# Another order of the work inside a step: depthwise halves, ScalarE's finishing passes and the row shifts of a two-layer convolution kernel

## The chip, the core and the metric

The kernel is one program on one NeuronCore of a Trainium2 chip, written directly for the five engines: TensorE (PE) multiplies, VectorE (DVE), ScalarE (ACT) and GpSimd (POOL) work on elements, and SyncE (SP) issues most transfers. Each engine runs its own list in order and waits for the others on semaphores. The metric is the device time of one execution in microseconds (us), as the median of several.

## What is computed

The input `x` has 8 images of 32 channels of 192x192, in float32. Two layers follow, each with a group norm `_gn` ahead and a residual sum behind:

```python
def _L0_conv_ref(x, w_off, b_off, w_dcn, b_dcn):
    off = (sigmoid(conv2d(x, w_off, b_off, 1, 1)) - 0.5) * 2.0      # 64 channels: x and y offsets in (-1, 1)
    ...
    sampled = v00*(1-wy)*(1-wx) + v01*(1-wy)*wx + v10*wy*(1-wx) + v11*wy*wx   # bilinear, at the offset place
    return conv2d(sampled.reshape(b, c, h, w), w_dcn, b_dcn, 1, 1)

def _L1_conv_ref(x, w1, b1, w2, b2):
    pooled = x.mean(axis=(2, 3))
    kernels = (relu(pooled @ w1 + b1) @ w2 + b2).reshape(b, 32, 3, 3)
    ...                                                              # depthwise 3x3 with these taps per image and channel
x = x + _L0_conv_ref(_gn(x), ...)
x = x + _L1_conv_ref(_gn(x), ...)
```

So there are three convolutions: that of the offsets (32 to 64 channels), that of the sampled image (32 to 32), and a depthwise one whose taps come from the mean of its own input.

## The kernel before

Partitions hold 4 rows x 32 channels. An image is cut into 12 chunks of 16 rows; there are 96 chunks in all (`TOTAL`), and every engine runs a loop over steps `i` = 0 to 114. Chunk `i` is at its first stage in step `i`, at the sampled convolution in step `i - 3` (`DCN_STEP`), and at the depthwise convolution in step `i - 19` (`DW_STEP`), since the taps need the whole image's sums. So steps 0 to 18 have no depthwise work, steps 19 to 95 have all three convolutions, and steps 96 to 114 empty the pipeline. `o` is the step's number within its image (0 to 11).

What a step does, and where:

- TensorE: `offsets(i, 0)` and `offsets(i, 1)` (L357, into `z`, 24 instructions each, weights 64 columns wide, so two run side by side); `deform(i-3, 0)` and `deform(i-3, 1)` (L397, into `dc`, 24 each, weights 32 columns wide, four side by side; more in the last chunk of an image, L401 to L406); `depthwise(i-19, 0)` and `(…, 1)` (L427, into `dw`, 8 each, 64 columns). In some steps small products for the statistics and taps follow (`sm`; L479 are the taps, at `o` = 5; `y_bias` at `o` = 7). The two depthwise halves share the one PSUM bank `dw`: a half can only start when ScalarE has emptied the one before (`o_done`). Only for the last image are two other banks used.
- ScalarE: `x_sums` (statistics of the next image from tiles `st`, L579 and L582, steps `o` = 1 to 8), `finish(i-19, 0)` (L571: `dw` to the output tile `ot`), `offset(i, 0)` (L536, `z` to `du`) and `side` (L543, mask `mu`), `y_square(i-4)` (L590, reads what VectorE's `evacuate(i-4)` wrote), `size` (L550), `offset(i, 1)`, `side`, `size` (the same to `dv` and `mv`), `finish(i-19, 1)`, and `sides(i+1)` (L557: the shifted copy `nb` of the next chunk).
- VectorE: `sample(i)` (L703 waits for `mu` and `nb`, L710 for `mv`, then interpolation up to `sr` at L731), then `evacuate(i-3)` (L743, `dc` plus the residual into `yr`, twice).
- SyncE issues: `store(i-20)` (L325), `y_shift` (L311 to L320, `yr` shifted by half the partitions into `yh`, for the depthwise convolution), `s_shift(i-1)` (L292 on, `sr` into `sh`, waits for `sample(i-1)`), `x_load(i+2)`, `st_load`, `residual(i-3)`. `y_shift` runs two steps ahead of the depthwise convolution that reads it, or one step ahead for the first chunk of an image.
- GpSimd: padding, the weights scaled by the statistics, and `pivot` (at `o` = 0), on which the first `x_sums` of an image waits.

`s_dmas(n)` says how many transfers `s_shift(n)` makes; `ring` sums this into the value that TensorE (before `deform`) and VectorE (before it overwrites `sr`) wait for. `s_shift` makes three transfers at the chunks 0, 3, 6 and 9 of an image and two at the others.

Of the kernel before, what the change touches and what calls it, by code (L numbers as in the profile page):

```python
# [66 lines left out]


def s_dmas(n):
    return 2 + (n % CHUNKS % SS == 0)  # L70


def r_dmas(n):
# [38 lines left out]
def block_kernel(nc, x, planes, w_off, b_off, w_dcn, b_dcn, w1, b1, w2, b2, consts, xr, out):  # L112
    with ExitStack() as ctx:
# [116 lines left out]
        def wait(eng, s, value):  # L230
            if value > 0:
                eng.wait_ge(s, value)
# [20 lines left out]
        def _(sp):  # L253
# [23 lines left out]
            def residual(n):  # L277
                b, j = divmod(n, CHUNKS)
                k = y_at(n)
                wait(sp, dw_mm, Q * (n - YS + 1))  # L280
                if n >= YS:
                    sp.wait_ge(y_sh[(n - YS) % HS], ring(n - YS, HS, h_dmas))
                sp.dma_start(yr[:, k:k + NB], xr[b, j]).then_inc(r_in[n % YS], 16)
# [18 lines left out]
            def y_shift(n):  # L302
                b, j = divmod(n, CHUNKS)
                k, h, done = y_at(n), h_at(n), y_sh[n % HS]
                lo, hi = slice(0, P // 2), slice(P // 2, P)
                if j == 0:
                    sp.wait_ge(y_row, y_rows(b + 1))
                    wait(sp, e_in, EDGES * 16 * (b - 1))
                    sp.dma_start(yf[hi, b % 2], yr[lo, k]).then_inc(f_in[b % 2], 16)
                wait(sp, dw_mm, Q * (n - HS + 1))  # L310
                sp.dma_start(yh[lo, h:h + NB], yr[hi, k:k + NB]).then_inc(done, 16)  # L311
                if j == CHUNKS - 1:
                    sp.wait_ge(f_in[b % 2], 16 * (b // 2 + 1))
                    sp.dma_start(yh[hi, h:h + NB - 1], yr[lo, k + 1:k + NB]).then_inc(done, 16)
                    sp.dma_start(yh[hi, h + NB - 1], yf[hi, b % 2]).then_inc(done, 16)
                elif n % YS == YS - 1:
                    sp.dma_start(yh[hi, h:h + NB - 1], yr[lo, k + 1:k + NB]).then_inc(done, 16)
                    sp.dma_start(yh[hi, h + NB - 1], yr[lo, 0]).then_inc(done, 16)
                else:
                    sp.dma_start(yh[hi, h:h + NB], yr[lo, k + 1:k + NB + 1]).then_inc(done, 16)  # L320
# [11 lines left out]
            for i in range(STEPS + 1):  # L332
                b, o = divmod(i, CHUNKS)
                if 0 <= i - DW_STEP - 1:
                    store(i - DW_STEP - 1)
                for n in (i - DW_STEP + 1, i - DW_STEP + 2):
                    if 0 <= n < TOTAL and (n % CHUNKS == 0) == (n == i - DW_STEP + 1):
                        y_shift(n)
                if 0 <= i - 1 < TOTAL:
                    s_shift(i - 1)  # L340
                if i + 2 < TOTAL:
                    x_load(i + 2)
                if b + 1 < B and o < STILES:
                    st_load(b + 1, o)
                if 0 <= i - DCN_STEP < TOTAL:
                    residual(i - DCN_STEP)
            for s in range(2):
                sp.wait_ge(o_out[s], 16 * TOTAL // 2)

        @block.tensor  # L350
        def _(pe):
# [9 lines left out]
            def offsets(n, i):  # L361
                b, j = divmod(n, CHUNKS)
                v = xv[n % XS]
                if i == 0:
                    pe.wait_ge(x_in[n % XS], ring(n, XS, x_dmas))
                    pe.wait_ge(pads, pads_set(n))
                    if j == 0:
                        pe.wait_ge(wo_ok, b + 1)
                wait(pe, z_read, 2 * (n - 1) + i + 1)
                for h in range(2):  # L370
                    k = slice(HALF * h, HALF * h + HALF)
                    last = conv(z[:, i, h, 0:HALF * W], wos[b % 2][:, i], v[:, ABOVE, k, :], v[:, BELOW, k, :])
                last.then_inc(off_mm, 1)
# [36 lines left out]
            def depthwise(n, q):  # L410
                b, j = divmod(n, CHUNKS)
                if q == 0:
                    if j == 0:
                        pe.wait_ge(wy_ok, b + 1)
                    pe.wait_ge(y_sh[n % HS], ring(n, HS, h_dmas))
                    if j == CHUNKS - 1:
                        pe.wait_ge(e_in, 16 * EDGES * (b + 1))
                if last_image(n):
                    if n == TOTAL - CHUNKS:
                        pe.wait_ge(y_done, Q * TOTAL)  # L420
                    pe.wait_ge(o_done, Q * n + q - 1)
                else:
                    wait(pe, o_done, Q * n + q)
                acc, k, h = dw_bank(n, q), y_at(n), h_at(n)
                for t in range(2):
                    for m, view in zip(halves, (yr[:, k:k + NB, q], yh[:, h:h + NB, q])):
                        last = nc.tensor.matmul(acc[m], wy[b % 2][:, q, t], view[:, :, t:t + OW],  # L427
                                                start=t == 0, stop=t == 1)
                last.then_inc(dw_mm, 1)
# [68 lines left out]
            for i in range(STEPS):  # L498
                b, o = divmod(i, CHUNKS)
                c, d = i - DW_STEP, i - DCN_STEP  # L500
                if 0 < b <= B and o == 7:
                    y_bias(b - 1)
                if c >= 0:
                    depthwise(c, 0)
                if i < TOTAL:
                    offsets(i, 0)
                    offsets(i, 1)
                if c >= 0:
                    depthwise(c, 1)
                if 0 <= d < TOTAL:  # L510
                    deform(d, 0)
                if 0 < b <= B and o == 5:
                    taps(b - 1)
                if 0 <= d < TOTAL:
                    deform(d, 1)
                if 0 < b <= B and o == 3:
                    y_means(b - 1)
                if 0 < b <= B and o == 4:
                    hidden(b - 1)
                if b + 1 < B:  # L520
                    if o == 9:
                        x_mean(b + 1)
                    if o == 10:
                        x_var(b + 1)
                    if o == 11:
                        x_biases(b + 1)

        @block.scalar
        def _(act):
# [83 lines left out]
            def read(what, b, dst, src, func=ACT.Identity, **kw):  # L613
                act.wait_ge(small, SMALL[what, b] + 1)
                nc.scalar.activation(dst, src, func, **kw).then_inc(small_rd, 1)
# [36 lines left out]
            for i in range(STEPS):  # L652
                b, o = divmod(i, CHUNKS)
                c, e = i - DW_STEP, i - DCN_STEP - 1
                if b + 1 < B and 0 < o <= STILES:
                    x_sums(b + 1, o - 1)
                    if o == STILES:
                        x_totals(b + 1)
                if 0 < b <= B and o == 4:
                    read("ym", b - 1, mvy[:], sm[:, C_YM:C_YM + 2])  # L660
                if 0 < b <= B and o == 5:
                    hidden_read(b - 1)
                if 0 < b <= B and o == 6:
                    read("tap", b - 1, tapr[:], sm[:, C_TAP:C_TAP + TAPS])
                if b + 1 < B and o == 10:
                    read("xm", b + 1, mx[(b + 1) % 2][:], sm[:, C_XM:C_XM + 1])
                if b + 1 < B and o == 11:
                    read("xv", b + 1, vx[:], sm[:, C_XV:C_XV + 1])
                if 0 < b < B and o == 0:
                    off_bias(b)  # L670
                if 0 < b <= B and o == 7:
                    wait(act, o_done, Q * CHUNKS * (b - 1))
                    read("wb", b - 1, wb[:], sm[:, C_WB:C_WB + Q], bias=mvy[:, 0:1])
                    act.wait_ge(small_rd, SMALL["wb", b - 1] + 1)
                if c >= 0:
                    finish(c, 0)
                if i < TOTAL:
                    offset(i, 0)
                    side(i, 0)
                if 0 <= e < TOTAL:  # L680
                    y_square(e)
                if 0 < b <= B and o == 3:
                    y_totals(b - 1)
                if i < TOTAL:
                    size(i, 0)
                    offset(i, 1)
                    side(i, 1)
                    size(i, 1)
                if c >= 0:
                    finish(c, 1)  # L690
                if i + 1 < TOTAL:
                    sides(i + 1)

        @block.vector
        def _(dve):
# [332 lines left out]
```

## Time and profile before

| | |
|---|---|
| median of 3 runs | 1600.87 us (1599.84 to 1601.72) |
| profiled execution: time, span of its instructions | 1599.84 us, 1598.0 us |
| TensorE busy (matmuls) | 1509.8 us, 94% |
| VectorE busy | 1362.4 us, 85% |
| ScalarE busy | 1054.3 us, 66% |
| GpSimd busy | 357.6 us, 22% |
| hardware DMA queue | 304.42 MB, 61.8% of 16 engines |
| the chain that ended last | PE 65%, DVE 17%, ACT 7%, DMA 5%, waiting to issue 4% |

The shares are means over a start, a long middle and a drain with different limits. The ends of matmuls are modelled in such a profile, their starts are recorded; so periods are best read from start to start.

### The profile page before, as it was taken

To read this page: it belongs to the slowest core of one execution; us is meant where nothing else is said; L and a number is where in the kernel's file an instruction comes from. 1 tells how busy PE (TensorE), PEld (TensorE's weight loads), DVE (VectorE), ACT (ScalarE), POOL (GpSimd) and SP (SyncE) were. 2 spreads that over 40 slices of the span, in tenths; PEclk is the share of its full clock that TensorE was granted. 3 is DMA by queue.
4 is the path that set the end of the run, shared out by engine and by line. 5 is a ranking of instruction groups with operands and counts; after the bars stand their busy time and mean duration, and the time that the engine had idled before them with its cause. 6 is when DMAs were issued, how large, how long until landed. Compare 5 with 4: busy or idle time off the path is not lost.

```text
span 1598.0 us, 29952 instructions
## 1 busy us (share of the span) xinstructions
PE 1509.8 (94%) x12048; PEld 660.1 (41%) x12048; DVE 1362.4 (85%) x1264; ACT 1054.3 (66%) x1594; POOL 357.6 (22%) x382
## 2 busy tenths in 40 slices
PE   3778888999999999999999999999999999999888
PEld 1333334444444444444444444444444444444343
DVE  3999999999998998989989998899999999899800
ACT  4667566675777667775677757876687765655423
POOL 3000421205031230405121051302404041410010
PEclk9899999999999999999999999999999999999999
DMA  7365454765767567675667757676576665656446
GB/s 247 109 193 154 125 162 151 218 193 173 234 192 251 177 190 238 200 229 159 220 203 224 219 156 241 193 235 189 179 250 202 210 189 161 199 163 199 121 129 226
DMA packets 225274, 307.78 MB, mean 193 GB/s; under 512 B 16656, under 2 KB 167552, under 8 KB 225136
## 3 DMA queue, kind: packets, MB, share of 16 engines
q1 hardware_dynamic: 223632, 304.42, 61.8%
q8 instruction: 95, 1.56, 0.4%
q0 software_dynamic: 1504, 1.45, 0.3%
q14 instruction: 43, 0.35, 0.1%
HBM read 190.18 MB, written 38.14 MB: 143 GB/s over the span
## 4 chain that ended last, share of the span: by engine, by line
PE 65%; DVE 17%; ACT 7%; DMA 5%; issue 4%; SPq 2%; POOL 0%; DVEq 0%; ACTq 0%; POOLq 0%
PE z L357 31%; PE dc L397 16%; PE dw L427 12%; DMA st<-in_planes 3%; DVE nb L720 3%; DVE nb L717 3%; DVE nb L722 3%; PE dc L427 2%; DVE xv L710 2%; DVE nb L724 2%; DVE nb L726 2%; DVE nb L711 1%; DVE yr L743 1%; PE dc L401 1%; ACT dv L536 1%
## 5 line engine op out<-in xcount | busy, mean ns | idle before, releaser
L357 PE MATMUL z<-xv,wos 128*64 128x384 f32 x4608 | 764.3, 487 | 10.7 <-ACT du L536 10.7
L357 PEld LDWEIGHTS z<-xv,wos 128*64 128x64 f32 x4608 | 333.4, 136 | 424.6 <-issue 416.3
L397 PE MATMUL dc<-sr,wds 128*32 128x384 f32 x2304 | 438.3, 522 | 36.2 <-DVE yr L743 36.2
L397 PE MATMUL dc<-sh,wds 128*32 128x384 f32 x2112 | 396.6, 523 | 0.0
L703 DVE COPY_PREDICATED nb<-mu,xv 128x2280 f32<-128x2280 uint16 x96 | 271.2, 2825 | 32.8 <-ACT mu L543 32.4
L427 PE MATMUL dw<-yr,wy 128*64 128x388 f32 x672 | 250.7, 494 | 7.1 <-ACT ot L571 7.1
L427 PE MATMUL dw<-yh,wy 128*64 128x388 f32 x672 | 250.9, 494 | 0.0
L397 PEld LDWEIGHTS dc<-sr,wds 128*32 128x32 f32 x2304 | 134.0, 111 | 274.1 <-issue 273.9
L557 ACT ACTIVATE nb<-xv 128x2292 f32<-128x2292 f32 x96 | 203.0, 2114 | 0.4 <-DVE sr L731 0.4
L536 ACT ACTIVATE du<-z,ob 128x768 f32<-128x768 f32 x96 | 86.1, 897 | 154.9 <-PE z L357 151.3
L710 DVE COPY_PREDICATED xv<-mv,xv 128x768 f32<-128x768 uint16 x96 | 103.1, 1074 | 83.1 <-ACT mv L543 62.8
L720 DVE TENSOR_TENSOR nb<-nb,du 128x1536 f32<-128x1536 f32 x96 | 170.0, 1771 | 3.3
L722 DVE TENSOR_TENSOR nb<-nb,xv 128x1536 f32<-128x1536 f32 x96 | 169.2, 1762 | 3.3
L717 DVE TENSOR_TENSOR nb<-nb,xv 128x1536 f32<-128x1536 f32 x96 | 169.0, 1760 | 3.3
L579 ACT ACTIVATE st<-st,npiv 128x1152 f32<-128x1152 f32 x56 | 70.4, 1257 | 146.5 <-DMA st<-in_planes 127.3
L590 ACT ACTIVATE junk<-yr,nmx 128x768 bf16<-128x768 f32 x96 | 89.6, 933 | 108.8 <-DVE yr L743 108.6
L571 ACT ACTIVATE ot<-dw,wb 128x388 f32<-128x388 f32 x168 | 96.7, 576 | 70.1 <-PE dw L427 66.4
L427 PEld LDWEIGHTS dw<-yr,wy 128*64 128x64 f32 x672 | 83.6, 135 | 127.2 <-issue 114.7
L743 DVE SCALAR_TENSOR_TENSOR yr<-dc,db,yr 128x384 f32<-128x384 f32 x192 | 110.5, 612 | 21.6 <-PE dc L406 9.5
L397 PEld LDWEIGHTS dc<-sh,wds 128*32 128x32 f32 x2112 | 123.3, 111 | 5.4 <-issue 5.4
L731 DVE TENSOR_TENSOR sr<-nb 128x768 f32<-128x768 f32 x96 | 92.2, 960 | 12.5
L711 DVE COPY_PREDICATED nb<-mv,nb 128x768 f32<-128x768 uint16 x96 | 102.3, 1065 | 0.0
(118 smaller groups left out, 1615.7 us busy)
## 6 DMA issues: line engine op xcount, KB each, us to landing
xv<-in_x SPq DMA_DIRECT2D x272, 384.0 KB, 4.7
yr<-in_xr SPq DMA_DIRECT2D x96, 392.0 KB, 7.0
out<-ot SPq DMA_DIRECT2D x96, 388.0 KB, 5.4
yh<-yr SPq DMA_DIRECT2D x179, 196.0 KB, 5.0
st<-in_planes SPq DMA_DIRECT2D x56, 576.0 KB, 7.1
sh<-sr SPq DMA_DIRECT2D x160, 194.0 KB, 2.8
sh<-sr SPq DMA_DIRECT2D x32, 145.5 KB, 2.5
yr<-in_planes SPq DMA_DIRECT2D x8, 576.0 KB, 9.9
```

What stands on the lines that cost most here:

```text
L357: last = nc.tensor.matmul(acc[m], weights[:, kx, :], view[:, :, kx:kx + W], start=kx == 0, stop=kx == 2)
L397: last = nc.tensor.matmul(dc[m, q, 0:NB * PAIRS], weights[:, kx, q], view[:, :, cols], start=first, stop=final)
L427: last = nc.tensor.matmul(acc[m], wy[b % 2][:, q, t], view[:, :, t:t + OW], start=t == 0, stop=t == 1)
L536: nc.scalar.activation(d[:].rearrange("p (h k) w -> p h (k w)", h=2), z[:, i, :, 0:HALF * W], ACT.Tanh, bias=ob[b % 2][:, i:i + 1], scale= ...
L557: nc.scalar.activation(nb[s][:, :, :, 1:W], v[:, :, :, 1:W], ACT.Copy)
L703: nc.vector.copy_predicated(q[:, :, :, 1:W - 1], m3[:, :, :, 1:W - 1], v[:, :, :, 3:W + 1]).then_inc(lerp, 1)
L710: nc.vector.copy_predicated(v[:, ABOVE, :, 1:W + 1], m1, v[:, BELOW, :, 1:W + 1]).then_inc(lerp, 1)
L711: nc.vector.copy_predicated(q[:, ABOVE], m1, q[:, BELOW]).then_inc(lerp, 1)
L717: nc.vector.tensor_tensor(two, two, own, ALU.subtract).then_inc(lerp, 1)
L720: nc.vector.tensor_tensor(two, two, u2, ALU.mult).then_inc(lerp, 1)
L722: nc.vector.tensor_tensor(two, two, own, ALU.add).then_inc(x_free, 1)
L743: nc.vector.scalar_tensor_tensor(out=y, in0=dc[:, q, 0:NB * PAIRS].rearrange("p (k w) -> p k w", w=PAIRS), scalar=db[b % 2][:, q:q + 1], i ...
```

## The change

Four lists are reordered and one count is changed.

- TensorE: `offsets(i, 0)` and `offsets(i, 1)` open the step; `depthwise(c, 0)` follows them (with `y_bias` ahead of it at `o` = 7), then `deform(d, 0)` with the taps, then `depthwise(c, 1)`, then `deform(d, 1)`.
- ScalarE: `finish(c, 0)` moves from ahead of `offset(i, 0)` to behind `size(i, 1)`, with the read of `wb` at `o` = 7; `sides(i + 1)` moves ahead of `finish(c, 1)`.
- SyncE: `y_shift` moves from behind `store` to the end of the step, behind `residual`.
- `s_dmas` no longer counts a third transfer at chunk 0 of an image; `s_shift` still makes it.

```diff
 def s_dmas(n):
-    return 2 + (n % CHUNKS % SS == 0)
+    return 2 + (n % CHUNKS % SS == 0 and n % CHUNKS > 0)
...
                 if 0 <= i - DW_STEP - 1:
                     store(i - DW_STEP - 1)
-                for n in (i - DW_STEP + 1, i - DW_STEP + 2):
-                    if 0 <= n < TOTAL and (n % CHUNKS == 0) == (n == i - DW_STEP + 1):
-                        y_shift(n)
                 if 0 <= i - 1 < TOTAL:
                     s_shift(i - 1)
                 if i + 2 < TOTAL:
...
                 if 0 <= i - DCN_STEP < TOTAL:
                     residual(i - DCN_STEP)
+                for n in (i - DW_STEP + 1, i - DW_STEP + 2):
+                    if 0 <= n < TOTAL and (n % CHUNKS == 0) == (n == i - DW_STEP + 1):
+                        y_shift(n)
...
                 c, d = i - DW_STEP, i - DCN_STEP
+                if i < TOTAL:
+                    offsets(i, 0)
+                    offsets(i, 1)
                 if 0 < b <= B and o == 7:
                     y_bias(b - 1)
                 if c >= 0:
                     depthwise(c, 0)
-                if i < TOTAL:
-                    offsets(i, 0)
-                    offsets(i, 1)
-                if c >= 0:
-                    depthwise(c, 1)
                 if 0 <= d < TOTAL:
                     deform(d, 0)
                 if 0 < b <= B and o == 5:
                     taps(b - 1)
+                if c >= 0:
+                    depthwise(c, 1)
                 if 0 <= d < TOTAL:
                     deform(d, 1)
...
-                if 0 < b <= B and o == 7:
-                    wait(act, o_done, Q * CHUNKS * (b - 1))
-                    read("wb", b - 1, wb[:], sm[:, C_WB:C_WB + Q], bias=mvy[:, 0:1])
-                    act.wait_ge(small_rd, SMALL["wb", b - 1] + 1)
-                if c >= 0:
-                    finish(c, 0)
                 if i < TOTAL:
                     offset(i, 0)
                     side(i, 0)
...
                     size(i, 1)
+                if 0 < b <= B and o == 7:
+                    wait(act, o_done, Q * CHUNKS * (b - 1))
+                    read("wb", b - 1, wb[:], sm[:, C_WB:C_WB + Q], bias=mvy[:, 0:1])
+                    act.wait_ge(small_rd, SMALL["wb", b - 1] + 1)
+                if c >= 0:
+                    finish(c, 0)
+                if i + 1 < TOTAL:
+                    sides(i + 1)
                 if c >= 0:
                     finish(c, 1)
-                if i + 1 < TOTAL:
-                    sides(i + 1)
```

## Rows read from the trace of the kernel before

**Rows 1.** Windows: start:end, length, busy us by engine, TensorE clock, DMA share, GB/s.

```profile
160.00:200.00 40.00, 34.51 (x244) 14.58 (x244) 37.65 (x34) 20.14 (x27) 18.08 (x14) 0.96 0.41 123
...
800.00:1000.00 200.00, 200.00 (x1652) 88.73 (x1649) 182.63 (x170) 142.80 (x215) 47.94 (x46) 1.00 0.67 209
```

**Rows 2.** Chain that ended last, 872 to 920 us: start, us, what.

```profile
873.93 7.74 PE z L357 x48
881.67 1.30 PE dw L427 x8
882.97 4.25 PE dc L397 x44
887.22 1.45 PE dw L427 x8
888.68 7.74 PE z L357 x48
```

**Rows 3.** Timeline of VectorE: the first instruction of steps 50 to 52 (`o` = 2, 3, 4).

```profile
802.50 2.83 DVE L703 COPY_PREDICATED nb<-mu,xv 128x2280 f32<-128x2280 uint16 x1
...
817.56 2.80 DVE L703 COPY_PREDICATED nb<-mu,xv 128x2280 f32<-128x2280 uint16 x1
...
833.58 2.79 DVE L703 COPY_PREDICATED nb<-mu,xv 128x2280 f32<-128x2280 uint16 x1
```

**Rows 4.** Waits over the whole span: us in total, times, longest.

```profile
DVE xv L710 <- ACT mv L543: 62.8, 77, 1.7
DVE nb L703 <- ACT mu L543: 32.4, 21, 18.0
PE dw L427 <- ACT ot L571: 7.1, 15, 0.7
```

**Rows 5.** Timeline of TensorE without depthwise work: a `dc` half alone, then `z`.

```profile
297.70 0.53 PE L397 MATMUL dc<-sr,wds 128*32 128x384 f32 x2
...
299.89 0.87 PE L357 MATMUL z<-xv,wos 128*64 128x384 f32 x4
```

**Rows 6.** Timeline of TensorE across a change from `dc` to `dw`.

```profile
901.50 0.50 PE L397 MATMUL dc<-sh,wds 128*32 128x384 f32 x1
901.93 0.54 PE L427 MATMUL dw<-yr,wy 128*64 128x388 f32 x1
```

**Rows 7.** Timeline of TensorE and ScalarE, step 56 (`o` = 8).

```profile
888.51 7.91 PE L357 MATMUL z<-xv,wos 128*64 128x384 f32 x48
...
896.93 0.88 ACT L536 ACTIVATE dv<-z,ob 128x768 f32<-128x768 f32 x1
...
899.32 0.57 ACT L571 ACTIVATE ot<-dw,wb 128x388 f32<-128x388 f32 x1
```

**Rows 8.** First `z` and `dv` of steps 51 and 62, first and last of twelve.

```profile
811.33 7.91 PE L357 MATMUL z<-xv,wos 128*64 128x384 f32 x48
...
820.28 0.89 ACT L536 ACTIVATE dv<-z,ob 128x768 f32<-128x768 f32 x1
...
979.07 7.91 PE L357 MATMUL z<-xv,wos 128*64 128x384 f32 x48
...
989.55 0.89 ACT L536 ACTIVATE dv<-z,ob 128x768 f32<-128x768 f32 x1
```

**Rows 9.** Timeline of TensorE and ScalarE, step 49 (`o` = 1).

```profile
778.45 7.91 PE L357 MATMUL z<-xv,wos 128*64 128x384 f32 x48
...
782.93 1.26 ACT L579 ACTIVATE st<-st,npiv 128x1152 f32<-128x1152 f32 x1 [4.35 <-POOL npiv L774]
...
789.27 0.89 ACT L536 ACTIVATE dv<-z,ob 128x768 f32<-128x768 f32 x1
```

**Rows 10.** SyncE's queue in step 56, and the median landing time of `yf`, us.

```profile
897.17 0.45 SPq L283 DMA_DIRECT2D yr<-in_xr  x1
...
yf<-yr SPq DMA_DIRECT2D x8, 49.0 KB, 6.4
```

**Rows 11.** Timeline of TensorE in the drain, 1500 to 1537 us.

```profile
1520.35 0.54 PE L427 MATMUL dw<-yr,wy 128*64 128x388 f32 x1 [0.69 <-ACT ot L571]
```

## The prediction

> **What bounds the kernel now.** I read first the windows [rows 1], because a share of 94% over the whole span says little of a kernel with a start, a middle and a drain. The reader is to see two regimes. Between 160 and 200 us TensorE is busy for 34.5 of 40 us and VectorE for 37.65: there is no depthwise work yet, and VectorE sets the pace. Between 800 and 1000 us TensorE is busy for 200.00 of 200 us at full clock, VectorE for 182.6, ScalarE for 142.8. From step 19 to step 95, 77 steps, TensorE sets the pace.
>
> Then the chain of waits for an ordinary middle step [rows 2]. It holds TensorE alone: offsets 7.74 us, a depthwise half 1.30, both deform halves 4.25, the other depthwise half 1.45, then the next offsets: 888.68 - 873.93 = 14.75 us a step. Note that the same eight instructions take 1.30 us behind `z` and 1.45 behind `dc`.
>
> VectorE is close behind. Two of its steps start 15.06 us apart at 802.50 and 817.56 [rows 3], so in ordinary steps VectorE is slower than TensorE by 0.3 us and falls back a little. The heavier steps of TensorE (the taps, the last chunk's extra products) let it catch up. The waits view [rows 4] has the little that the engines now wait for each other: VectorE 62.8 us for `mv`, 32.4 for `mu` (18.0 of it once, at the start), TensorE 7.1 us for a `dw` bank that ScalarE hasn't emptied.
>
> One caution on the 200.00 of 200 us: the Trainium skill, "Perfetto Trace Analysis", section "Per-engine timelines", says that the end of a TensorE instruction is an estimate. By that rule a full row doesn't by itself exclude short waits, and the middle could hide idle time that a better order wins back; this is the third rival below. I count from start to start, where such time would show as a long period.
>
> **TensorE: nothing removed, more changes between kinds of product.** All instructions stay. Before, a step runs dc, dw, z, dw: the array goes once into and once out of the products with 32-column weights. After, it runs z, dw, dc half, dw, dc half: twice. The trace prices this at two places.
>
> - A `dc` half by itself takes 299.89 - 297.70 = 2.19 us [rows 5]. Two of them are 4.38, the joined pair is 4.25 [rows 2]: +0.13.
> - The first product of 64 columns behind `dc` starts 0.43 us behind the last `dc` start [rows 6], and the whole half takes 1.45 instead of 1.30 [rows 2]: +0.15. Before, one thing in a step stood behind `dc` (a `dw` half); after, two do (a `dw` half and `z`), so this is paid once more.
>
> That is +0.28; I take 0.3, since the `dw` half in the middle has a change on both sides, which no row shows. Bounds: 0.15 if only the second price is paid, 0.42 if the `dw` half between two `dc` halves pays 0.14 again. 77 x 0.3 = +23 us (12 to 32). It lies wholly on the path, since TensorE has no idle time there.
>
> The Trainium skill has a rule that speaks against the order: "TensorEngine Tiling (Array Packing)", section "Key Properties", says that switching the tiling mode, other than going to another tile of the same mode, drains the engine. The 0.43 us start to start at such a switch falls short of a full drain if the modelled 0.50 us of the last product [rows 6] is its length. By the rule a switch would cost 0.07 more, two more switches 0.14 a step, and the 77 steps 34 us in place of the 23 that the rows give.
>
> **TensorE: a new wait for the `dw` bank.** This is the part that could go most wrong. Count from the first `z` of a step, at 0. `depthwise(c, 0)` ends at about 9.1 (7.74 + 1.30), `deform(d, 0)` at 11.3, and `depthwise(c, 1)` then needs `finish(c, 0)`, which ScalarE now does behind `size(i, 1)`, the place where `finish(c, 1)` was. In step 56 `dv` starts at 896.93 and the pass at that place ends at 899.89, 2.96 later [rows 7]. `dv` can't start before the second `z` group is done, at about 8.0, so `finish(c, 0)` ends at 11.0 at best, 0.3 us ahead of need. So the wait is the start of `dv` less 8.3, where that is above zero. Behind the waiting instruction stand `deform(d, 1)` and the next step's `z`, so all of it is on the path.
>
> How late is `dv`? It hangs on `y_square`, which waits for VectorE's `evacuate`. In the image that starts at step 51, `dv` starts 8.9, 8.9, 8.7, 8.0, 8.0, 8.4, 8.7, 8.7, 9.1, 8.7, 10.2 and 10.5 us after `z` [rows 8] (the rows are the first and the last of these 12). The drift from 8.0 to 8.7 in ordinary steps is VectorE's 15.06 against 14.75 [rows 2, 3]. After the change TensorE takes 15.05, so the drift stops and `dv` stays near 8.0 to 8.3: no wait. What is left:
>
> - `o` = 1: the first `x_sums` waits 4.35 us for `pivot`, so `du` is late and `dv` starts 789.27 - 778.45 = 10.8 behind `z` [rows 9]. Without a finishing pass of 0.5 us ahead of `du` that is 10.3: 2.0 us of wait. Over the five images that have this some 4 us, since it is smaller in the others.
> - `o` = 3: `y_totals` puts small passes ahead of `dv`; VectorE's step is 833.58 - 817.56 = 16.02 instead of 15.06 by them [rows 3]. Less what there is of room: 0.4 each. `o` = 2, late `st`: 0.2 each. `o` = 0, one more small pass: 0.1 each. Together 4 us over six images.
> - Step 19: VectorE has set the pace until then and `dv` comes late once; of that wait 1 us more than the steps behind it lose now.
>
> Together +9 us (0 if `dv` is always early; 31 if the mean lateness of now, 8.7, stays in ordinary steps: 77 x 0.4).
>
> **The drain.** In steps 96 to 98 the second `dw` half now waits 0.69 us for its bank [rows 11]. With a `dc` half between, this is filled: -2, switches +1. VectorE, less far behind at step 95 by about 1 us, ends earlier against TensorE: -1. Sum -2 (0 to -4).
>
> **ScalarE.** The passes are the same in number. `sides(i+1)` starts when it did, since one `finish` replaces the other ahead of it; `finish(c, 1)` is needed only by `dw` of the next step, 7.7 us after its `z`. `du` is earlier by 0.5 in steps where `x_sums` holds it up; this shortens VectorE's waits, not TensorE's work: 0.
>
> **SyncE.** `y_shift` goes past `s_shift`, `x_load`, `st_load` and `residual`. In step 56 `residual` is issued at 897.17 [rows 10], so `y_shift` would start about 9.1 us behind `z`, take 2 to 3 us to issue for two chunks, and land 6.4 us later [rows 10]: at about 18. For the first chunk of an image it is read in the next step at 15.05 + 7.7 = 22.8; the depthwise half, now behind `z`, gives back part of the lead. All other chunks have a step more. The next `store` waits for `finish(c, 1)` at 13.8, so nothing queues behind `y_shift`; the transfers ahead of it keep their place. Cost 0, up to 2 us an image (14) if the cover of 4 to 5 us is used up.
>
> **The count.** `s_dmas` lower by one at chunk 0 makes TensorE and VectorE wait for 16 less on that slot, and 16 less again with each image. `sh` is issued more than a step ahead of `deform`, and TensorE has no idle time for it in the middle [rows 1]: 0 either way.
>
> **Sum.** 1599.84 + 23 + 9 - 2 = 1630 for an execution like the profiled one; the median of the runs lies 1.0 above: 1631 us.
>
> **Rivals.**
>
> - The bank wait decides (0.13). If ScalarE's path gets no earlier, each step waits 0.4 us or more: 1631 + 31 - 9 = 1653, and 1665 at 0.55. For it: only 0.3 us of room at best, and ScalarE, VectorE and TensorE then form one loop. Against it: VectorE's 15.06 fits in 15.05 nearly exactly.
> - The switch costs nothing more (0.08): then only 9 - 2 is left, 1608. For it: a `dc` half could overlap with `dw`. Against it: 2.19, and 1.45.
> - VectorE's wait is the true limit, and it gets shorter (0.07): faster. With `finish(c, 0)` out of the way of `du`, `mu` comes sooner; all that VectorE waits for `mu` behind the start is 32.4 - 18.0 = 14.4 us [rows 4], with the drain 1585. It decides only if TensorE's 200 of 200 us hides slack of more than the 0.3 us a step that the new order adds. Against it stands that the chain in the middle never leaves TensorE [rows 2].
> - The new waits and switches fit into such slack and nothing is left (0.06): 1601.
> - Forecast, 1620 to 1643: 0.66.
>
> The range 1605 to 1653 leaves out about 2 in 10: the two cases at or under 1601, and the upper part of the bank wait. A difference under 0.2% (3.2 us) can't be told from none here. Faster 0.07, within 0.2% 0.06, slower 0.87.
>
> **What would show it.** An ordinary middle step of 15.0 to 15.1 us from `z` to `z`; `dc` in two pieces of 2.2; waits of `dw` for `ot` of some 10 us in all, the longest at `o` = 1; VectorE waiting for `mu` in more steps, since it would then be the faster engine. Wrong if the step stays at 14.75 (no switch price), if `dw` waits in every step, if `dc` or `dw` waits for a `yh` or `sh` transfer, or if TensorE's clock falls in the middle, which it does nowhere there now [rows 1].

## The result, and the profile after

The changed kernel takes 1628.7 us (median; 1627.22 to 1629.97) beside 1601.3 for the kernel before on the same chip: a ratio of 1.0173, 95% interval 1.0156 to 1.019. It is slower by 27 us, where 30 was forecast. Run once more with the last experiments it gave 1631.1 us and 1.0183 (1.0163 to 1.0203). The profiled execution spans 1628.2 us with a mean granted TensorE clock of 0.986; that of the kernel before spans 1598.0 us with 0.985.

The windows that answer to [rows 1] (start:end, length, busy us of PE, PEld, DVE, ACT, POOL, clock, DMA share, GB/s):

```profile
160.00:200.00 40.00, 33.83 (x241) 14.35 (x236) 37.63 (x34) 19.41 (x26) 18.79 (x15) 0.96 0.40 117
...
800.00:1000.00 200.00, 199.57 (x1590) 82.56 (x1588) 177.99 (x164) 140.27 (x211) 41.91 (x46) 1.00 0.69 206
```

TensorE is as busy as before, but it gets through fewer instructions in 200 us: 1590 instead of 1652. Only the direction of this can be read, since some records of products are missing from a trace: experiment 7 below has the pace of the kernel before and 1623 records. The time did not go into idle stretches; the same instructions lie further apart. The chain of waits of an ordinary step, against [rows 2] (start, us, what):

```profile
903.27 7.89 PE z L357 x48
911.16 1.30 PE dw L427 x8
912.46 2.21 PE dc L397 x23
914.67 1.45 PE dw L427 x8
916.13 2.26 PE dc L397 x22
918.39 6.92 PE z L357 x41
```

The step (56, `o` = 8; the last row is cut by the edge of the window) is 918.39 - 903.27 = 15.12 us, where step 55 of [rows 2] has 14.75. The price stands where it was looked for. `z` takes 7.89 behind `dc` instead of 7.74 behind `dw`: +0.15. The `dw` halves take 1.30 behind `z` and 1.45 behind `dc`, as before. The two `dc` halves take 2.21 and 2.26, 4.47 together in place of 4.25 joined: +0.22, where +0.13 was reckoned.

ScalarE and TensorE in that step 56, against [rows 7] and [rows 8]:

```profile
903.20 7.96 PE L357 MATMUL z<-xv,wos 128*64 128x384 f32 x48
...
911.21 0.90 ACT L536 ACTIVATE dv<-z,ob 128x768 f32<-128x768 f32 x1 [0.40 <-PE z L357]
...
913.62 0.57 ACT L571 ACTIVATE ot<-dw,wb 128x388 f32<-128x388 f32 x1
...
914.61 0.54 PE L427 MATMUL dw<-yr,wy 128*64 128x388 f32 x1
```

`dv` starts 8.0 us behind `z`, now released by TensorE itself, and `finish(c, 0)` ends at 914.19, which is 11.0; the `dw` half starts 914.61 - 903.20 = 11.4 us behind `z`. The room of 0.3 to 0.4 us is there. Step 27 (`o` = 3) shows where it ends: there `finish(c, 0)` ends at 11.4, and the step is 15.41 us, against 15.36 in experiment 1 below, where nothing waits for this bank. The waits view, against [rows 4], says the same from the other side: VectorE, now the faster engine, waits more for `mu`.

```profile
DVE xv L710 <- ACT mv L543: 64.5, 77, 1.7
DVE nb L703 <- ACT mu L543: 59.1, 39, 17.6
PE dw L427 <- ACT ot L571: 9.2, 9, 3.1
PEld dw L427 <- ACT ot L571: 56.6, 68, 3.9
```

The last row is the load of the depthwise weights (PEld), not the product: it now waits for the bank 68 times, so in most of the 77 steps (before: 10.8 us, 9 times). In ordinary steps this costs nothing, as the products of `dc` still run meanwhile: steps at `o` = 8 without another wait take 15.12 us here and in experiment 1. So the margin is thin in every step, but it holds.

One step is quite unlike the others: step 19, the first with depthwise work. TensorE:

```profile
312.00 7.96 PE L357 MATMUL z<-xv,wos 128*64 128x384 f32 x48
...
321.13 0.51 PE L427 MATMUL dw<-yr,wy 128*64 128x388 f32 x1 [0.77 <-DMA yh<-yr]
...
328.13 0.91 PE L427 MATMUL dw<-yr,wy 128*64 128x388 f32 x1 [3.12 <-ACT ot L571]
...
333.34 0.87 PE L357 MATMUL z<-xv,wos 128*64 128x384 f32 x4
```

and the windows there:

```profile
325.00:330.00 5.00, 1.88 (x7) 0.77 (x8) 4.22 (x4) 4.94 (x7) 0.00 (x0) 0.81 0.86 245
330.00:335.00 5.00, 5.00 (x38) 1.47 (x36) 4.86 (x5) 3.06 (x6) 0.00 (x0) 0.85 1.02 344
```

The second `dw` half waits 3.12 us for its bank, and behind the idle stretch TensorE's clock falls for a while to the lower of its two levels, 1.2 instead of 2.4 GHz. The granted clock of 0.81 and 0.85 is a mean over windows that hold both levels; from 328.1 to 331.3 us it is 0.50. A product takes 0.91 us instead of 0.51, and the `dw` half and the `dc` half behind the wait take 2.8 and 2.4 us instead of 1.45 and 2.26: some 1.5 us are the clock's. The step takes 21.34 us.

By segments, from the starts of `z` in the two profiled executions (us):

| segment | before | after | difference |
|---|---|---|---|
| start to `z` of step 19 | 314.7 | 312.0 | -2.7 |
| steps 19 to 26 | 125.0 | 132.3 | +7.3 |
| steps 27 to 94 | 1049.4 | 1074.0 | +24.6 |
| `z` of step 95 to the end | 108.9 | 109.8 | +0.9 |

The first and last rows are mostly bookkeeping: 1.4 us of a depthwise half stands ahead of `z` before and behind it after (0.5 us of `y_bias` too, in the step `o` = 7). The four differences sum to 30.1 us; the medians are 27.4 us apart. The two profiled executions are the slowest of the changed kernel (1630.0 us) and the fastest of the one before (1599.84), so the table overstates the loss by some 3 us.

### The profile page after: what moved, and what is told of

The parts are those of the page before. It is cut to its first block, busy times and chain, and to the rows that moved or that the text cites. A ratio compares the mean times of both kernels' runs of the same rounds, so it can differ in the third digit from the quotient of the medians.

```text
span 1628.2 us, 29952 instructions
## 1 busy us (share of the span) xinstructions
PE 1535.3 (94%) x12048; PEld 644.3 (40%) x12048; DVE 1359.2 (83%) x1264; ACT 1053.2 (65%) x1594; POOL 326.2 (20%) x382
## 3 DMA queue, kind: packets, MB, share of 16 engines
q0 software_dynamic: 1504, 1.45, 0.3%
## 4 chain that ended last, share of the span: by engine, by line
PE 65%; DVE 14%; ACT 9%; DMA 4%; issue 4%; SPq 2%; POOL 1%; DVEq 0%; ACTq 0%; POOLq 0%
PE z L357 31%; PE dc L397 16%; PE dw L427 11%; DMA st<-in_planes 3%; DVE nb L722 2%; DVE nb L720 2%; DVE nb L717 2%; ACT dv L536 2%; PE dc L427 2%; ACT mv L543 1%; DVE xv L710 1%; PE dc L401 1%; DVE nb L724 1%; DVE nb L726 1%; DVE nb L711 1%
## 5 line engine op out<-in xcount | busy, mean ns | idle before, releaser
L357 PEld LDWEIGHTS z<-xv,wos 128*64 128x64 f32 x4608 | 327.9, 137 | 425.7 <-issue 414.4
L397 PE MATMUL dc<-sr,wds 128*32 128x384 f32 x2304 | 448.2, 520 | 35.8 <-DVE yr L743 35.7
L397 PE MATMUL dc<-sh,wds 128*32 128x384 f32 x2112 | 406.7, 521 | 0.0
L397 PEld LDWEIGHTS dc<-sr,wds 128*32 128x32 f32 x2304 | 122.9, 110 | 298.1 <-issue 297.5
L743 DVE SCALAR_TENSOR_TENSOR yr<-dc,db,yr 128x384 f32<-128x384 f32 x192 | 110.5, 612 | 21.7 <-DMA yr<-in_xr 9.9
L397 PEld LDWEIGHTS dc<-sh,wds 128*32 128x32 f32 x2112 | 113.4, 111 | 3.0 <-issue 3.0
L711 DVE COPY_PREDICATED nb<-mv,nb 128x768 f32<-128x768 uint16 x96 | 100.4, 1046 | 0.0
## 6 DMA issues: line engine op xcount, KB each, us to landing
yr<-in_planes SPq DMA_DIRECT2D x8, 576.0 KB, 10.3
```

The source lines that it names most:

```text
L357: last = nc.tensor.matmul(acc[m], weights[:, kx, :], view[:, :, kx:kx + W], start=kx == 0, stop=kx == 2)
L397: last = nc.tensor.matmul(dc[m, q, 0:NB * PAIRS], weights[:, kx, q], view[:, :, cols], start=first, stop=final)
L711: nc.vector.copy_predicated(q[:, ABOVE], m1, q[:, BELOW]).then_inc(lerp, 1)
L743: nc.vector.scalar_tensor_tensor(out=y, in0=dc[:, q, 0:NB * PAIRS].rearrange("p (k w) -> p k w", w=PAIRS), scalar=db[b % 2][:, q:q + 1], i ...
```

## The experiments

Each ratio is against runs of the kernel before on the same chip.

**1. The kernel before with the deform halves parted, nothing else.**

```diff
-                if c >= 0:
-                    depthwise(c, 1)
                 if 0 <= d < TOTAL:
                     deform(d, 0)
...
+                if c >= 0:
+                    depthwise(c, 1)
                 if 0 <= d < TOTAL:
                     deform(d, 1)
```

> The kernel before with one edit: the second depthwise half stands between the two deform halves. ScalarE's and SyncE's lists and the count stay as before, so the bank is emptied early and no new wait for it can arise. Theory (each further pair of changes between 64-column and 32-column products costs 0.3 us a step): an ordinary middle step of 15.05 to 15.1 us instead of 14.75, 1601 + 76 x 0.32 = 1625 us. Rival (the time of the whole change is the wait for the dw bank): the step stays at 14.75 and the time at 1601 to 1604 us.

1622.4 us, 1.0137 (1.0124 to 1.015). The chain of an ordinary step:

```profile
897.19 7.74 PE z L357 x48
904.93 2.21 PE dc L397 x23
907.14 1.45 PE dw L427 x8
908.60 2.26 PE dc L397 x22
910.86 1.45 PE dw L427 x8
912.31 7.74 PE z L357 x48
```

15.12 us, as in the changed kernel, with ScalarE's old list. From `z` of step 19 to that of step 95 it takes 21.7 us more than the kernel before. So most of the loss needs no wait for the bank: four fifths by the medians (1.37 of 1.73%), 21.1 of 30.2 us by the profiled executions.

**2. The changed kernel with the deform halves joined again.** `depthwise(c, 1)` goes behind `deform(d, 1)`:

```diff
-                if c >= 0:
-                    depthwise(c, 1)
                 if 0 <= d < TOTAL:
                     deform(d, 1)
+                if c >= 0:
+                    depthwise(c, 1)
```

> The changed kernel with one edit: the second depthwise half goes behind the second deform half, so z, dw half, dc, dc, dw half: one pair of changes as in the kernel before, everything else of the change kept. Theory (switches): the ordinary step is back at 14.75 to 14.8 us and VectorE (15.06) falls behind again; step 19 still loses some 2 us; 1600 to 1605 us. Rival (ScalarE's new order or the later shifts cost by themselves, by waits for the bank or for yh): over 1615 us with the step above 14.9.

1607.5 us, 1.004 (1.0026 to 1.0055), 2.5 us above what was expected. From here to the changed kernel, the same parting of the halves costs 1.0173 - 1.004 = 1.3%, or 21 us: the price of experiment 1 from the other side. The ordinary step is back:

```profile
889.32 7.74 PE z L357 x48
897.06 1.30 PE dw L427 x8
898.37 4.31 PE dc L397 x47
902.68 1.45 PE dw L427 x8
904.13 7.74 PE z L357 x48
```

14.81 us. The profiled execution is the slowest of the six (1603.5 to 1610.2 us) and has more left above the kernel before than the 6.5 us of the medians: 1.8 us at step 19, some 6 us spread over the steps behind it to step 95, and 3 us of the drain. VectorE waits 20.1 us for residual rows, 19.2 of it behind 1480 us, instead of 4.5; why these land later there is open.

**3. The price dosed: three pairs of changes a step.** The kernel before, with the second depthwise half and the second deform half cut once more, so that TensorE runs dc, dw quarter, dc third of a half, dw quarter, dc rest (both functions get an argument for the column shifts that they do):

```diff
-                if c >= 0:
-                    depthwise(c, 1)
...
+                if c >= 0:
+                    depthwise(c, 1, (0,))
+                if 0 <= d < TOTAL:
+                    deform(d, 1, (0,))
+                if c >= 0:
+                    depthwise(c, 1, (1,))
                 if 0 <= d < TOTAL:
-                    deform(d, 1)
+                    deform(d, 1, (1, 2))
```

> The kernel before with one part of the price doubled: the second depthwise half is cut into its two column shifts, and the second deform half into its first shift and the other two, so the array goes three times into the 32-column products and out (before: once; with one depthwise half between the deform halves: twice, which measured 1.0137). Theory (a price per pair of changes): twice the rise, an ordinary step of 15.35 to 15.45 us and 1640 to 1650 us. Rival (the rise comes once, from starting a deform half apart from the other, however often): no more than 1627 us.

1648.3 us, 1.0297 (1.0281 to 1.0313). 1.0137 for one more pair, 1.0297 for two (from `z` of step 19 to that of step 95: 21.7 and 44.8 us): the price is paid per pair. The chain:

```profile
904.14 0.80 PE dw L430 x4
904.94 0.82 PE dc L398 x8
905.77 0.80 PE dw L430 x4
906.57 1.52 PE dc L398 x14
908.09 1.45 PE dw L430 x8
909.54 7.74 PE z L357 x48
```

A depthwise half in two pieces takes 1.60 us instead of 1.45 in one, the deform half 2.34 instead of 2.21 to 2.26. A change from `z` to `dw`, both with 64-column weights, also changes the bank, the weights and the data, and costs nothing that the rows show: `dw` takes 1.30 us there. So it is the change between the two kinds of product that costs; that it is the width of the weights and nothing else in `dc` is likely, but was not tested by itself.

**4. TensorE's new list alone, and ScalarE's new list alone,** each on the kernel before.

> The kernel before with TensorE's new list alone. ScalarE keeps finish(c, 0) ahead of offset(i, 0), and now waits there for a product that TensorE makes only behind both z groups, at 9.1 us, so du starts at 9.7 instead of 4.1 and mu at 11.5. Theory: VectorE's late evacuate then holds the deform of the next step, TensorE idles about 0.6 us a step; step 15.6 to 15.8 us, 1660 to 1680 us: the change of ScalarE's list is what makes the new TensorE list bearable. Rival (ScalarE's list hardly matters, VectorE absorbs the delay): 1625 to 1630 us, as the whole change.

1692.0 us, 1.0574 (1.0558 to 1.0589): above the range that was expected. ScalarE now waits for the depthwise product ahead of `du`, and TensorE waits for VectorE:

```profile
DVE nb L703 <- ACT mu L543: 141.2, 68, 17.2
...
PE dc L397 <- DVE yr L743: 96.0, 60, 8.3
```

The wait for `evacuate` is 36.2 us in the kernel before, 96.0 here. The loop comes out worse than an even 0.6 us a step: steps at `o` = 1 and 4 take 17.4 to 19.5 us (15.3 and 15.6 in the changed kernel), with waits of 2.2 to 2.3 us for VectorE in them.

> The kernel before with ScalarE's new list alone. TensorE keeps the second depthwise half behind z, at 7.74 us, and finish(c, 0) now ends at 11.0 at best. Theory (the new wait for the bank lies wholly on the path): a wait of 3.2 us in each of 77 steps, step 18.0 us, 1601 + 245 = 1846 us, more if TensorE's clock falls by the idle time. Rival (TensorE or VectorE has slack that takes it up): under 1700 us.

1954.2 us, 1.2205 (1.2182 to 1.2229): 108 us beyond the 1846 that the wait alone would give. The window and the chain say why:

```profile
800.00:1000.00 200.00, 167.50 (x1244) 67.45 (x1242) 138.13 (x129) 109.40 (x168) 23.18 (x39) 0.92 0.51 156
```

```profile
907.94 0.83 ACT dv L550
908.77 0.48 ACT ot L571
...
909.29 2.85 PE dw L427 x8
912.14 4.35 PE dc L397 x45
```

TensorE idles about 3 us for the bank in each step (260.4 us in all, 7.1 before), its clock falls behind that in most steps (0.92 mean), and the depthwise half then takes 2.85 us instead of 1.30. In 22 of the 76 steps 19 to 94 no product takes over 0.56 us, so there the clock held. Of these, 18 take 18.1 to 18.7 us, near the 18.0 that was expected; all other steps take 19.6 or more. So the bank wait is real and dear where the order allows it; in the changed kernel the two lists fit each other.

**5. The later shifts and the count undone** in the changed kernel (`y_shift` behind `store`, three transfers counted at chunk 0).

> The changed kernel with two parts undone: y_shift back behind store, and the third transfer counted again. Theory: both cost nothing in the middle; step 19 gets its yh on time (0.8 us); 1627 to 1629 us, no difference that can be told. Rival (the later shifts hold the first depthwise of an image, or contend with other transfers): 6 us or more less.

1632.3 us, 1.0196 (1.018 to 1.0211), against 1.0173 and 1.0183 of the changed kernel: no difference that these intervals can tell, though 3 us above what was expected. The `dw` half of step 19 no longer waits for `yh`, and nothing is won by it. The `dc` half behind it waits for VectorE instead, and the same 3.12 us for the bank follow:

```profile
323.54 0.54 PE L397 MATMUL dc<-sr,wds 128*32 128x384 f32 x2 [1.00 <-DVE yr L743]
```

The two parts were undone together, so that each by itself costs nothing is not shown. The lower count is no saving either, and it leaves a guard out. `s_shift` still makes three transfers at chunk 0, so the waits for that slot fall short by 16 for each image begun; from the third image on that is all three transfers of a chunk, and then only the lead in time keeps `deform` from reading `sh` before it has landed.

**6. `finish(c, 0)` 0.75 us sooner** in the changed kernel:

```diff
                     side(i, 1)
-                    size(i, 1)
...
                 if c >= 0:
                     finish(c, 0)
+                if i < TOTAL:
+                    size(i, 1)
```

> The changed kernel with one edit: finish(c, 0) stands ahead of size(i, 1) instead of behind it, so it ends 0.75 us sooner and TensorE has 1.1 us of room instead of 0.3. Theory (some 5 us of the middle are waits for the bank in steps where dv is late, and one of some 5 us is at step 19): the small waits at o = 0, 1, 8 and 11 go, step 19 keeps most of its wait; 4 us less than the changed kernel, 1624 to 1626 us. Rival (the rise above the switches has another cause): as the changed kernel, 1629 us.

1626.2 us, 1.0156 (1.0143 to 1.017): some 3 to 4 us below the changed kernel, near the limit of what can be told. In the profiled execution the steps at `o` = 0, 1, 8 and 11 lose their waits (15.06, 15.08, 15.12 and 16.41 us instead of 15.18, 15.22, 15.38 and 16.64), and step 19 takes 19.74 us instead of 21.34:

```profile
326.19 0.91 PE L427 MATMUL dw<-yr,wy 128*64 128x388 f32 x1 [2.40 <-ACT ot L571]
```

It waits 2.40 us instead of 3.12, and the product behind the wait again takes 0.91 us, so the clock fell here too.

**7. `y_square` behind the mask, in the kernel before.** This aims at the regime where VectorE sets the pace:

```diff
-                if 0 <= e < TOTAL:
-                    y_square(e)
-                if 0 < b <= B and o == 3:
-                    y_totals(b - 1)
                 if i < TOTAL:
                     size(i, 0)
                     offset(i, 1)
                     side(i, 1)
+                if 0 <= e < TOTAL:
+                    y_square(e)
+                if 0 < b <= B and o == 3:
+                    y_totals(b - 1)
+                if i < TOTAL:
                     size(i, 1)
```

> The kernel before with one edit: y_square (and y_totals) stand behind the mask mv instead of ahead of size(i, 0), so VectorE no longer waits 0.75 us for mv in each step. Theory (VectorE sets the pace only where there is no depthwise work, TensorE by itself in the middle): steps 5 to 18 shorten from 15.3 to about 14.6 us each, the middle stays at 14.75; 1588 to 1594 us, faster than both kernels. Rival (VectorE's 15.06 us holds the middle too): 1560 us or less. Rival (y_square later holds something else): 1601 us or more.

1588.8 us, 0.992 (0.9905 to 0.9934): faster than both kernels. The first 19 steps end at 306.0 instead of 314.7 us (steps 5 to 18 take 14.6 us each instead of 15.2), and steps 27 to 94 take 1049.0 against 1049.4. VectorE between 168 and 184 us:

```profile
168.72 2.83 DVE L704 COPY_PREDICATED nb<-mu,xv 128x2280 f32<-128x2280 uint16 x1
171.65 1.07 DVE L711 COPY_PREDICATED xv<-mv,xv 128x768 f32<-128x768 uint16 x1
...
183.15 2.87 DVE L704 COPY_PREDICATED nb<-mu,xv 128x2280 f32<-128x2280 uint16 x1
```

No wait ahead of L711, and 14.43 us from step to step. In the middle it is worth nothing:

```profile
800.00:1000.00 200.00, 200.00 (x1623) 87.06 (x1623) 179.66 (x169) 142.16 (x223) 43.53 (x46) 1.00 0.66 209
```

**8. The same idea on the changed kernel** (`y_square` and `y_totals` behind `finish(c, 0)`), and the changed kernel again.

> The changed kernel with y_square (and y_totals) behind finish(c, 0), so dv no longer hangs on VectorE and finish(c, 0) ends at its earliest in every step. Theory (the change is 21 to 24 us of switches and 5 to 6 us of waits for the bank, most of them at step 19): the waits go, the switches stay; against the kernel before with y_square behind the mask (0.992) only the switches are left, 1.006 to 1.009, 1611 to 1616 us, the ordinary step still 15.07. Rival (the waits are not set by VectorE's evacuate): 1620 us or more.

> The changed kernel itself, once more, beside the others on the same chip: 1.0173 with an interval of 0.2% before, so 1626 to 1632 us. It tells how far the ratios of the single experiments can be compared (finish sooner 1.0156, shifts and count back 1.0196).

1616.6 us, 1.0092 (1.0075 to 1.0109), just outside what was expected, and 1631.1 for the changed kernel. Against experiment 7 this is 1.0092 / 0.992 = 1.0173, the ratio of the whole change. So by the medians, taking VectorE out of the path of `dv` did not remove clearly more than it did in the kernel before. The profiled executions show a few us: from `z` of step 19 to that of step 95 this kernel takes 5.1 us less than the changed one, 3.4 of it at step 19, and experiment 7 only 0.3 less than the kernel before. Step 19 still waits 1.34 us and step 20 another 1.10 for the bank. The steps at `o` = 0 and 11 keep their 15.18 and 16.6 us, so what they lose does not hang on VectorE. In the first and the last chunk of an image ScalarE has one more pass between `side` and `finish(c, 0)`, which therefore ends 11.5 us behind `z` instead of 11.0. In the kernel before, where the same pass is, step 48 (`o` = 0) shows it:

```profile
774.79 0.46 ACT L565 ACTIVATE mv<-zero,half 32x192 bf16<-32x192 f32 x1
```

## Why the prediction held, and where it missed

- **The sum.** 1600 + 23 + 9 - 2 was forecast. The profiled executions have 32 us more from step 19 to 95 and 2 less outside it, nearly the forecast; the medians have 27.4 instead of 30. The mechanism held for the largest term. For the second the agreement is luck, as its parts show below.
- **What bounds the middle.** TensorE, and it has no slack there. Held: experiment 7 takes VectorE's waits away and the middle does not move by a microsecond; experiment 1 adds 0.3 us of TensorE's time a step, and the way from `z` of step 19 to that of step 95 is 21.7 longer.
- **The switch price.** 77 x 0.3 = 23 was forecast, 21.7 measured in experiment 1, twice that in experiment 3. Its two parts are 0.15 as forecast and 0.22 instead of 0.13 in the step shown; over the 76 steps the mean is 0.29. By the rule of the Trainium skill, "TensorEngine Tiling (Array Packing)", section "Key Properties", that a change of mode drains the engine, I had reckoned 34 us as an estimate from a product's modelled 0.50 us. The runs bear out that a change of mode costs time, each time; 21.7 is less than a drain reckoned so.
- **The wait for the bank.** +9 was forecast. Against experiment 1, the profiled changed kernel takes 10.3 us more from step 19 to 95, of which 0.5 is `y_bias`, which now falls within step 19; the medians of the two are only 6 us apart (1.0173 against 1.0137). So the sum was near, and by luck, for its parts were not. Step 19 was put at +1 and is 4.7: `dv` comes 12.8 us behind `z` and the half waits 3.12 us, and the clock falls behind it, which the prediction did not price. The pivot steps (`o` = 1) were put at 4 and are 1.1. The steps at `o` = 0, 2 and 3 were put at 4 and are 0.5. Not forecast were 1.7 us at `o` = 11, where the pass of L565 stands ahead of `finish(c, 0)`, and 1.5 us at `o` = 8 (a late `st` in two of six). Of the signs named, some 10 us of waits of `dw` for `ot` came (9.2), but the longest is at step 19 (3.1) and not at `o` = 1 (0.15).

  At `o` = 1 the prediction carried VectorE's old lateness over: with VectorE less far behind, `st` lands sooner relative to `z`, and `pivot` has it at once. GpSimd in step 49 before and after:

```profile
781.11 1.73 POOL L774 TENSOR_SCALAR npiv<-st 128x1 f32<-128x1 f32 x1 [3.51 <-DMA st<-in_planes]
```

```profile
792.13 1.62 POOL L774 TENSOR_SCALAR npiv<-st 128x1 f32<-128x1 f32 x1
```

  Before, that is 2.7 us behind `z` (778.45), after 1.0 (791.1), and there is no wait for `st` ahead of it. In experiment 1, with SyncE's and ScalarE's old lists, it starts 0.2 us ahead of `z`; so neither of these lists brings it forward.
- **The drift of `dv`.** Held: 8.0 us behind `z` in nearly every ordinary step after, where it crept to 8.7 before.
- **The drain.** -2 was forecast. The last segment is 0.9 longer, with 1.4 for the depthwise half that now stands behind `z`: -0.5. The term was mis-sized. The waits of 0.69 us in steps 96 to 98 did go, but for one of 0.09, and the wait of `deform` for VectorE is 4.8 us instead of 5.6, as forecast. But a wait of 1.73 us of `dw` for its bank came at 1568 us, so that behind 1480 us these waits are 4.6 us in all, little less than the 5.2 before.
- **SyncE and the count.** 0 forecast, nothing found together in experiment 5. The one wait for `yh` in the loaded steps, 0.77 us, is at step 19, where the prediction had 4 to 5 us of cover; with the wait for the bank behind it, it decides nothing (experiment 5). With it, two of the prediction's signs of being wrong came, a wait for `yh` and a fall of the clock, both in this one step; from 340 to 1480 us the granted clock is 1.00.
- **The rivals.** The bank wait as the main cause falls with experiment 1, a free switch and slack in TensorE's full rows with 1 and 3, VectorE as the true limit with 7. The caution of the Trainium skill ("Perfetto Trace Analysis", "Per-engine timelines") that TensorE's ends are estimates applies to the row of 200.00 of 200; that row hid no slack here, since the 0.3 us a step of experiment 1 came out in full.

## What to carry to other kernels

When one engine is full, count the changes between kinds of work in its list as instructions of their own: find one such change in the trace, take its price from start to start, and multiply. A wait that the new order creates should be placed on the same clock as the work ahead of it; if it fits in steady state, look at the first step of the new regime, where the engines still stand in the old phase. And a wait that repeats in every step is worth removing only in the regime whose pace it sets, which can be the short one at the start.

## What the runs showed of the hardware

- A change from products with 64-column weights to products with 32-column weights and back costs about 0.3 us in this stream of float32 products, per pair: 1.0137 for one more a step, 1.0297 for two. A change from `z` to `dw`, both with 64 columns, costs nothing in the rows (1.30 us for the half, 1.45 behind `dc`).
- TensorE's clock fell to the lower level at an idle stretch of 3.12 us in step 19 (0.50 from 328.1 to 331.3 us) and at one of 2.40 us in experiment 6. Behind waits of 1.34 and 1.10 us in experiment 8 the first product took 0.54 us, as at the full clock.
- Where about 3 us of waiting came back every step (experiment 4, ScalarE's list alone), the clock fell in most steps: mean 0.92, and 1954 us in place of the 1846 of the expected waits; some 15 of the 108 us are longer waits (260.4 us instead of 245).
- In the changed kernel's window of 800 to 1000 us, with waits for the bank of 0.05 to 0.15 us, the clock stayed at 1.00.
